# Issuing each accumulating transfer of a state-space scan one product later on GpSimd

**Profile.** The page is one execution under the profiler, slowest core; times in us unless marked ns, Lnnn a source line. Parts: engine busy times, 40 slices in busy tenths (PEclk is TensorE's granted clock), DMA queues, the critical chain, the costliest instruction groups (busy, mean ns, idle before and its releaser), DMA issues.

```text
span 4945.0 us, 45551 instructions
## 1 busy us (share of the span) xinstructions
PE 4125.9 (83%) x13184; PEld 2397.2 (48%) x13184; DVE 4477.6 (91%) x5290; ACT 3561.6 (72%) x6434; POOL 3992.4 (81%) x2681
## 2 busy tenths in 40 slices
PE   3358888888888888888888888888888888888899
PEld 1125455455555455555455545455545545555555
DVE  4989999999999999999999999999999999999951
ACT  4667777777777777777787777788777777777653
POOL 3888888888888888888888888888888888888860
PEclk7669999999999999999999999999999999999999
DMA  4887778778778878778878778878777877777850
GB/s 137 177 170 166 161 170 176 167 165 170 162 166 176 173 161 173 165 163 172 175 162 173 164 160 174 175 167 171 163 162 170 178 168 166 165 161 164 174 111 9
DMA packets 262507, 801.34 MB, mean 162 GB/s; under 512 B 31264, under 2 KB 31536, under 8 KB 253552
## 3 DMA queue, kind: packets, MB, share of 16 engines
q0 software_dynamic: 156672, 604.05, 62.1%
q1 hardware_dynamic: 105584, 194.39, 13.4%
HBM read 176.52 MB, written 17.83 MB: 39 GB/s over the span
## 4 chain that ended last, share of the span: by engine, by line
DVE 26%; POOL 23%; issue 16%; ACT 12%; DMA 12%; PE 11%; SPq 0%; POOLq 0%; DVEq 0%; ACTq 0%
POOL hbuf L834 15%; DMA yacc<-hbuf 12%; DVE hbuf L712 11%; DVE dbu_ps L702 6%; DVE dtu L688 4%; PE f_ps L257 4%; ACT da L470 3%; POOL yacc L844 3%; PE r_ps L310 2%; PE r_ps L299 2%; DVE t_acc L670 2%; ACT dtu L590 2%; DVE dtu L751 2%; PE f_ps L291 1%; POOL o_n L867 1%
## 5 line engine op out<-in xcount | busy, mean ns | idle before, releaser
L834 POOL TENSOR_TENSOR hbuf<-hbuf,c_s 128x1024 f32<-128x1024 f32 x1024 | 2724.9, 2661 | 26.2 <-DVE hbuf L712 25.6
L712 DVE TENSOR_TENSOR_SCAN hbuf<-da,dbu_ps 128x512 f32<-128x512 f32 x2048 | 2377.6, 1201 | 181.8 <-DMA yacc<-hbuf 173.7
L470 ACT ACTIVATE da<-dt,vec 128x508 f32<-128x508 f32 x2048 | 1347.2, 708 | 22.2 <-DVE hbuf L712 21.3
L844 POOL DMA_DIRECT2D yacc<-hbuf x1024 | 907.0, 886 | 555.2 <-POOL hbuf L834 281.8
L257 PE MATMUL f_ps<-t_t,w_s 128*128 128x512 f32 x2048 | 1088.6, 667 | 297.3 <-DVE t_acc L670 273.4
L702 DVE TENSOR_TENSOR dbu_ps<-dtu,b_ps 128x512 f32<-128x512 f32 x2048 | 1315.6, 681 | 2.7 <-PE b_ps L252 0.7
L510 ACT ACTIVATE h<-f_ps,bn 128x512 f32<-128x512 f32 x1024 | 784.6, 769 | 678.5 <-PE f_ps L257 675.6
L291 PE MATMUL f_ps<-wo_s,h 128*128 128x256 f32 x4096 | 1041.8, 383 | 0.9 <-ACT h L510 0.9
L257 PE MATMUL f_ps<-h,w_s 128*128 128x512 f32 x2048 | 937.8, 595 | 27.9 <-DVE t_acc L670 27.1
L291 PEld LDWEIGHTS f_ps<-wo_s,h 128*128 128x128 f32 x4096 | 744.5, 192 | 195.8 <-issue 114.6
L257 PEld LDWEIGHTS f_ps<-t_t,w_s 128*128 128x128 f32 x2048 | 412.0, 208 | 809.4 <-issue 406.0
(11 more groups left out here) (87 smaller groups left out, 3390.3 us busy)
## 6 DMA issues: line engine op xcount, KB each, us to landing
yacc<-hbuf POOLq DMA_DIRECT2D x1024, 512.0 KB, 5.7
c_s<-c_hbm SPq DMA_DIRECT2D x512, 256.0 KB, 3.6
dt<-yacc POOLq DMA_DIRECT2D x32, 1024.0 KB, 10.0
dt<-zs POOLq DMA_DIRECT2D x32, 1024.0 KB, 10.1
x_in<-in_x SPq DMA_DIRECT2D x32, 512.0 KB, 6.0
t_acc<-in_x SPq DMA_DIRECT2D x32, 512.0 KB, 6.2
out_y<-t_acc SPq DMA_DIRECT2D x32, 512.0 KB, 5.8
w_s<-in_w SPq DMA_DIRECT2D x2, 2048.0 KB, 9.8
```

Of the source, the lines that this page charges most:

```text
L470: ins = act.activation(by_time(da[s % 2][:, d, :], 1), by_time(dt[par][:, d, :], 1), ACT.Exp, scale=a_neg[:, d, s:s + 1])
L712: dve.tensor_tensor_scan(hbuf[s % 2][:, c, :], da[s % 2][:, c, :], dbu_ps[:, c % 2, :], 0.0, ALU.mult, ALU.add).then_inc(scan_done, 1)
L834: pool.tensor_tensor(h, h, c, ALU.mult).then_inc(hp_done, 1)
L844: pool.dma_start(y, h, accum_op=ALU.add).then_inc(y_moved[half], 16)
```

**Timings so far.**

| what | value |
|---|---|
| time, median of 3 runs | 4947.89 us (4947.8 to 4948.79) |
| profiled execution: its own time / span | 4947.23 us / 4945.0 us |
| VectorE (DVE) busy | 4477.6 us, 91% |
| TensorE (PE) busy | 4125.9 us, 83% |
| GpSimd (POOL) busy | 3992.4 us, 81% |
| ScalarE (ACT) busy | 3561.6 us, 72% |
| DMA queue of the accumulating transfers, share of 16 engines' span | 62.1% |
| chain that ended last, by engine | DVE 26%, POOL 23%, issue 16%, ACT 12%, DMA 12%, PE 11% |

**Computes.**

```python
def step(h, inps):
    dt_t, B_t, C_t, u_t = inps
    dA = jnp.exp(dt_t[..., None] * A)
    h = h * dA + dt_t[..., None] * B_t[:, None, :] * u_t[..., None]
    y = jnp.einsum('bds,bs->bd', h, C_t)
    return (h, y)
...
y = ys.transpose(1, 0, 2) + u * D_param
y = y * jax.nn.silu(z)
return y @ W_out.T
...
x = x + _L0_conv_ref(_ln_c(x), ...)
t = t + _L0_ffn_ref(_ln_t(t), ...)
```

**Change tried.** GpSimd's order within a state was: product of the second half of state `s - 1`, its add, product of the first half of state `s`, its add. Now the add of a half stands behind the product of the half that follows. The two adds of the last state of a group still stand behind their own products, the first of them behind the add of the second half of the state before it. What is computed stays the same, and so do the waits inside `product` and `add`.

```diff
@@ -855,7 +855,7 @@
                     if scan and s > 0:
                         product(k, s - 1, 1)
-                        add(k, yacc[par], s - 1, 1)
+                        add(k, yacc[par], s - 1, 0)
@@ -883,7 +883,10 @@
                     if scan:
                         product(k, s, 0)
-                        add(k, yacc[par], s, 0)
+                        if s > 0:
+                            add(k, yacc[par], s - 1, 1)
+                        if s == DS - 1:
+                            add(k, yacc[par], s, 0)
```

**After the run.** Change in run time: +4.2%.

The kernel with the adds moved took 5152.76 us (median of 4 runs, 5151.19 to 5160.65) against 4947.85 us: a ratio of 1.0418, 95% interval 1.0402 to 1.0435, or some 205 us more. The execution profiled for the page has a span of 5158.4 us (before: 4945.0 us).

The account below looks back on a forecast made before the run. It took a loop over three engines (scan, GpSimd product, add's landing, scan two states later) to set the pace. Added waits of 190 us less 65 us saved gave 125 us more, some 5070 us, range 4940 to 5190 us.

Parts of the forecast that it names:

- the path and the sign: Scan, GpSimd product, add, landing, scan two states later: the add lands about 3 us later; slower, chance 0.77.
- the saved wait: On GpSimd, an add idles about 0.3 us until its own product finishes, 281.8 us in all; behind a later product, gone.
- the loss per group: VectorE's scans waiting for landings: two waits a group grow by 3 us each, in 32 groups, about 190 us.
- no slack in ordinary states: Where GpSimd keeps up, ordinary states have little slack left, and slow landings, up to 10.9 us, now stop VectorE.
- a way of 14 us: From scan to landing after the change, 2.3 + 2.7 + 0.6 + 2.7 + 5.7 us, against 15 to 17 us for two states.
- The half that the prediction followed as its example: One half's scan ends at 2491.07; with its add 3 us later, the scan needing its buffer waits about 3 us.
- the gain of 65 us: Of GpSimd's 281.8 us of adds idling behind their products, 65 us counts, as the chain gives GpSimd 23% of the span.
- The faster outcome: GpSimd lags less, landings come no later where they matter, and the 65 us are kept: 4883 us; chance of faster 0.16.

**Why the prediction was right in direction and short in size.**

**Main cause.** An add that stands behind the next product also stands behind whatever else GpSimd does in between: gating, a layer-norm step that waits for ScalarE, a 1024 KB transfer into `dt`. Nine halves a group are in that place. With these nine adds put back behind their own products, and the other 21 left delayed, the kernel took 4938.16 us against 4946.48 us before; with only these nine delayed it took 5140.71 us, against 5152.76 us for the whole change. The 5140.71 us are not the nine delays alone: in that kernel adds also wait 579.7 us for one another's landings, against 167.1 us with the whole change.

**Held: the path and the sign.** The prediction saw that the add's landing frees one of two scan buffers, that VectorE's scan two states later waits for it, and that the delay outweighs the saved wait. VectorE's waits for landings rose from 173.7 to 405.7 us, and with a third buffer the same change cost 32 us (4968.65 against 4936.47 us) in place of 205 us. The 32 us beside the buffers were in no term of the prediction; VectorE's operations took 35.9 us more in that pair of kernels, and no run tested whether that is the whole of it.

**Mis-sized: the loss per group.** It took two waits a group to grow by 3 us, 190 us in 32 groups. The waits grew by 232.0 us, 7.25 us a group, and not by a uniform product and issue step: the waits of five of the 32 scans of a group grew by 311.3 us together, while two others, 95.6 us before, vanished. That 190 us came near is in part luck, as it was not worked out from these places. The add of the second half of state 5 went out 9.2 us after its product, of which GpSimd stood 4.42 us for ScalarE. The Trainium skill, "PSUM — Partial Sum Buffer", section "Engine vs sequencer instructions", calls GpSimd's queue a strict FIFO; the trace agrees, as this add had its product ready and still waited those 4.42 us. The add of the second half of state 9 went behind the first transfer into `dt`, and the scan of state 11 that needs its buffer waited 139.3 us over the run (16.4 before). With the transfers issued one product later, behind those adds, the kernel took 5098.17 us, 55 us less than with the whole change.

**Failed: no slack in ordinary states.** The prediction worked out a way of 14 us against 15 to 17 us for two states and concluded that slow landings would stop VectorE in ordinary states. In the kernel after, the scans that wait for an add with a lone product ahead of it in states 3 to 6 lose next to nothing; two states took VectorE 15 to 19 us there, before and after (medians by half). The half that the prediction followed as its example, the first of state 7, was to make the scan of state 9 wait about 3 us; the waits of that scan grew from 14.4 to 34.0 us over the whole run, 0.6 us a group. With only the 21 halves delayed that have a lone product behind them, the kernel was no slower than before. That is a balance: VectorE's waits for landings were 65.8 us longer (239.5 us), mostly in the scans of states 3, 8 and 12, and its operations 51.7 us shorter.

**Failed: the gain of 65 us.** The 281.8 us that adds had stood behind their products did vanish (13.0 us are left), but with the whole change GpSimd waited 573.7 us for scans in front of its products, against 25.6 us before, so that no gain shows in the time. With the nine adds put back the kernel came out some 8 us faster than before; VectorE's 51.7 us of shorter operations are enough for that, so how much of the saved wait reached the end stays open. The faster outcome that the prediction priced at 4883 us rested on this gain and on landings no later where they matter; they came later.

The forecast of 5070 us, 125 us of loss, thus missed about 80 us of the 205, by the term of the loss (190 forecast, 232.0 in the waits) and the gain that was set against it (65 forecast, none seen). Part of these 107 us came back through VectorE's shorter wait for the experts' products (30.1 us less).

**What to carry to other kernels.**

Before an issue is moved behind a later instruction on an engine that works in order, write out the engine's whole sequence for one period and look at what lies between the two, waits for other engines and large transfers of the same queue above all; a delay of one cheap instruction may be free on balance where a delay behind one wait costs a stall per period. Sum an engine's waits by their place in the period: the waits here stood at eight places and named their causes, while the total alone fits a uniform delay as well. And a wait that is taken away need not come back as time: with a third buffer 173.7 us of VectorE's waits went, and the kernel gained 10 us.

**What the runs showed of the hardware.**

VectorE's operations with two operands in SBUF took very different times for the same work. These are rows of VectorE's lines by source in the kernel after (durations ns, min/median/max):

```profile
L751 DVE TENSOR_TENSOR dtu<-dtu,dt x32: 2268/5130/5277, 88.3 to 4848.0; 128x2048 f32<-128x2048 f32 x32
...
L735 DVE TENSOR_TENSOR lg<-lg,sm x32: 174/2187/2510, 347.9 to 5063.4; 128x16 f32<-128x16 f32 x32
```

The same in the kernel before, and a third such operation there:

```profile
L723 DVE SCALAR_TENSOR_TENSOR yacc<-zs,yacc x32: 2265/4266/5173, 69.4 to 4578.5; 128x2048 f32<-128x2048 f32 x32
L751 DVE TENSOR_TENSOR dtu<-dtu,dt x32: 2270/2276/4505, 86.5 to 4634.9; 128x2048 f32<-128x2048 f32 x32
```

The operation at L735 on a tile of 128x16 took 174 ns at best and 2187 ns in the median, nearly a whole GpSimd product (2.35 us). One case after: the 128x16 operation began at 2505.30 and ended at 2507.49, while a GpSimd product ran from 2505.09 to 2507.46. The scans, whose second input lies in PSUM, held their 1.18 to 1.22 us beside the same products. The Trainium skill, "SBUF — State Buffer", section "SBUF: two separate sides", describes a port pair that VectorE and GpSimd lock for a whole instruction, the other blocking in full, where a VectorE operation has two SBUF inputs and a GpSimd operation reads SBUF; these rows agree. So a change of GpSimd's order alone moved VectorE's busy time, from 4477.6 to 4494.4 us with the whole change and to 4425.9 us with the nine halves put back. Four operations with two operands in SBUF (L723, L735, L744, L751) make up 12.5 of the 16.8 us more and 51.4 of the 51.7 us less; L723 fell from 125.1 to 73.2 us in the latter.

With three buffers, the same change moved the 128x16 operation further:

```profile
L735 DVE TENSOR_TENSOR lg<-lg,sm x32: 174/2744/3295, 330.3 to 4840.0; 128x16 f32<-128x16 f32 x32
L735 DVE TENSOR_TENSOR lg<-lg,sm x32: 174/5330/7057, 330.6 to 4868.3; 128x16 f32<-128x16 f32 x32
```

The first row is the order of before, the second the order of after. In one case of the second, the operation began at 2843.42, within the first of two products that follow each other without a gap (from 2842.14 and from 2845.05), and ended at 2848.75 with the second (2848.72). Over the run this made 153.7 us in place of 58.6.
